# A macaron block with routed experts on one core: the stages placed anew, all inputs normalised first, weights' low parts on GpSimd

## The diff under test

- All four sequences are normalised and split before the first unit (before: two there, two in the middle of the first routed phase). Buffers for it grow from 2 to 4.
- The low parts of the eight experts' first weights are made by GpSimd, one subtraction each, ahead of its unit loop, instead of by VectorE. ScalarE makes a scaled float32 copy beside each high part for this.
- First weights are loaded ahead of second weights. The second biases go through a DRAM buffer into 2 partitions, and their product has 2 rows instead of 128.
- Every stage of router, attention and row transposes has a new place. TensorE and ScalarE now take stages in two places of each step, before and after the second product (or the copy of its rows). Some router functions of VectorE are cut in two, so that what another engine waits for comes first.
- Gathers run 8 routed tiles ahead instead of 7 units, weight copies 4 instead of 3, with 6 buffers for weights instead of 4. `KNOWN`, the step from which a phase's gathers may start, is 7, 19, 60, 90 instead of 4, 22, 58, 85.

The order of the units stays as it is (eight empty steps are added at the end).

```diff
...
+LAG = 2
+ORDER = [("S", 0, 0, 1), ("R", 0, 0, RT), ("R", 1, 0, RT), ("S", 1, 0, 1), ("R", 2, 0, RT), ("S", 2, 0, 1), 
+         ("R", 3, 0, RT), ("S", 3, 0, 1), ("none", 8)]
+UNITS, STEP = [], []
+NSTEP = 0
+for part, *which in ORDER:
+    added = [] if part == "none" else units_of(part, *which)
+    UNITS += added
+    STEP += range(NSTEP, NSTEP + len(added))
+    NSTEP += which[0] if part == "none" else len(added)
 NU = len(UNITS)
...
-PE_ATT = dict(att_tr={(0,): 2.1, (1,): 3.1}, qk={(0,): 3.5, (1,): 5.5}, v={(0,): 3.6, (1,): 5.6},
-              scores={(0, 0): 6.1, (0, 1): 6.2, (1, 0): 9.1, (1, 1): 9.2},
-              pt={(0, 0): 10.5, (0, 1): 10.7, (1, 0): 13.5, (1, 1): 13.7},
-              pv={(0, 0): 11.5, (0, 1): 11.7, (1, 0): 14.5, (1, 1): 14.7}, proj={(0,): 12.8, (1,): 16.1})
-ACT_ATT = dict(att_xn={(0,): 0.6, (1,): 1.6}, att_hi={(0,): 2.1, (1,): 3.1}, qk32={(0,): 3.5, (1,): 5.5},
-               exp={(0,): 9, (1,): 12},
-               pt32={(0, 0): 10.5, (0, 1): 10.7, (1, 0): 13.5, (1, 1): 13.7})
-DVE_ATT = dict(att_stats={(0,): 0.1, (1,): 0.3}, att_lo={(0,): 2.1, (1,): 3.1},
...
-B0, B1 = R0[0] + RT + 5, S0[1] + 9
...
-    ("place", 0): 1.5, ("final", 0): 3, ("gates", 0): 4, ("masks",): 9.2,
...
+PE_AT = {
+    ('tr', 1, 0): 1.01, ('tr', 1, 1): 1.015, ('pos', 0): 2.51, ('tr', 1, 2): 5.51, ('tr', 1, 3): 5.515,
+    ('idx', 0): 7.51, ('logits', 1): 7.52, ('turn_w',): 7.53, ('xtr', 0, 0): 7.54, ('xtr', 0, 1): 8.51,
...
+    ('scores', 0, 1): 42.51, ('v', 1): 43.01, ('xtr', 1, 7): 44.51, ('scores', 1, 0): 45.01, ('scores', 1, 1): 45.02,
+    ('pt', 0, 0): 46.01, ('pv', 0, 0): 46.51, ('pt', 0, 1): 46.52, ('xtr', 1, 8): 46.53, ('xtr', 1, 9): 46.54,
+    ('pt', 1, 0): 46.55, ('pv', 0, 1): 46.56, ('pv', 1, 0): 46.57, ('pt', 1, 1): 46.58, ('proj', 0): 46.59,
+    ('pv', 1, 1): 47.01, ('proj', 1): 48.51, ('tr', 2, 0): 50.01, ('tr', 2, 1): 50.015, ('xtr', 1, 10): 50.02,
+    ('xtr', 1, 11): 50.03, ('tr', 2, 2): 52.51, ('tr', 2, 3): 52.515, ('logits', 2): 52.52, ('pos', 2): 54.51,
+    ('idx', 2): 59.51, ('xtr', 2, 0): 61.51, ('xtr', 2, 1): 63.51, ('att_tr', 2): 63.52, ('xtr', 2, 2): 63.53,
...
+ACT_AT = {
+    ('tanh', 0): 3.01, ('w_hi',): 7.01, ('xevict', 0, 0): 7.02, ('xevict', 0, 1): 8.01, ('tanh', 1): 9.01,
...
+DVE_AT = {
+    ('lo', 2): 0, ('evict', 1, 0): 2.68, ('evict', 1, 1): 2.685, ('gap', 0): 3.16, ('lo', 3): 4, ('place', 0): 4.45,
+    ('tiles', 0): 7.31, ('final', 0): 7.42, ('evict', 1, 2): 7.48, ('evict', 1, 3): 7.485, ('wo',): 7.56,
+    ('masks',): 7.6, ('pick', 1): 7.94, ('gates', 0): 9.01, ('gap', 1): 9.1, ('w_lo',): 9.74, ('gates', 1): 10.43,
...
+POOL_AT = {
+    ('att_pow', 0): 36.67, ('att_pow', 1): 37.85, ('xres', 0): 38.81, ('xres', 1): 39.26, ('pow', 4): 47.71,
...
+SP_AT = {
+    ('attention',): 0, ('rows', 1): 4, ('load_y', 0): 34, ('rows', 2): 52, ('load_y', 1): 57, ('rows', 3): 81,
+    ('load_y', 2): 88, ('store', 0): 95, ('store', 1): 99, ('load_y', 3): 119, ('store', 2): 131, ('store', 3): 131.5,}
 SPLIT_HI_AT = {e: e // 2 for e in range(8)}
-SPLIT_LO_AT = {e: 2 + 2 * (e // 4) for e in range(8)}
-
-ROWS_AHEAD, WEIGHTS_AHEAD = 7, 3
-KNOWN = [4, 22, B0 + 22, B1 + 22]
+
+ROWS_AHEAD, WEIGHTS_AHEAD = 8, 4
+KNOWN = [7, 19, 60, 90]
...
+def ahead(r, by):
+
+    return max(STEP[ROUTED[max(r - by, 0)]], KNOWN[UNITS[ROUTED[r]].ph])
...
-        WR = 4
+        WR = 6
...
+        NR = 4
...
-        NORMS = [("pre", 0), ("pre", 1)] + [("pre" if s[0] == "stats" else "att", s[1]) for s in in_order(
+        NORMS = [("pre", b) for b in range(NBLK)] + [("pre" if s[0] == "stats" else "att", s[1]) for s in in_order(
...
             load_x(0)
             load_x(1)
-            load_w(SHARED)
+            load_w1(SHARED)
             load_x(2)
             load_x(3)
+            load_w2(SHARED)
+            store_biases()
             for e in range(E):
-                load_w(e)
-            for n in range(-1, NU + LAG):
+                load_w1(e)
+            load_biases()
+            store_rows(0)
+            for e in range(E):
+                load_w2(e)
+            for n in range(NSTEP):
                 extras(n)
-                for r, u in enumerate(ROUTED):
-                    if max(u - WEIGHTS_AHEAD, KNOWN[UNITS[u].ph]) == n:
+                for r in range(4 * RT):
+                    if ahead(r, WEIGHTS_AHEAD) == n:
...
+            def split_lo(e):
+                pool.wait_ge(w_scaled, e + 1)
+                pool.tensor_tensor(w1_part(e, 1), w1_raw[:, e].rearrange("p (c f) -> p c f", f=P), w1_part(e, 0),
+                                   ALU.subtract).then_inc(w1_split, 1)
...
+            inv_std("pre", 2)
+            inv_std("pre", 3)
+            for e in range(E):
+                split_lo(e)
+            for n in range(NSTEP + 1):
                 extras(n)
                 for r, u in enumerate(ROUTED):
-                    if u + LAG + 1 == n:
+                    if STEP[u] + LAG + 1 == n:
                         give_back(r)
-                for r, u in enumerate(ROUTED):
-                    if max(u - ROWS_AHEAD, KNOWN[UNITS[u].ph]) == n:
+                for r in range(4 * RT):
+                    if ahead(r, ROWS_AHEAD) == n:
...
-            for n in range(NU + LAG):
-                if n < NU:
-                    first_product(n)
-                if n >= LAG:
-                    second_product(n - LAG)
-                extras(n)
+            for n in range(NSTEP):
+                if n in UNIT_AT:
+                    first_product(UNIT_AT[n])
+                extras(n, 0)
+                if n - LAG in UNIT_AT:
+                    second_product(UNIT_AT[n - LAG])
+                extras(n, 1)
...
-            def split_hi(e, n):
+            def split_shared_hi():
+                act.wait_ge(w1_loaded[SHARED], 16)
+                act.activation(sw1[:, 0:FC, :], w1_raw[:, SHARED].rearrange("p (c f) -> p c f", f=P), ACT.Copy, scale=WS)\
+                    .then_inc(w_hi_done, 1)
+
+            def split_hi(e):
+
                 act.wait_ge(w1_loaded[e], 16)
-                to = sw1[:, 0:FC, :] if e == SHARED else w1_part(e, 0)
-                act.activation(to, w1_raw[:, e].rearrange("p (c f) -> p c f", f=P), ACT.Copy, scale=WS)\
-                    .then_inc(w_hi_done, 1)
+                act.activation(w1_part(e, 0), w1_raw[:, e].rearrange("p (c f) -> p c f", f=P), ACT.Copy, scale=WS)
+                act.activation(w1_raw[:, e], w1_raw[:, e], ACT.Copy, scale=WS).then_inc(w_scaled, 1)
...
-            split_hi(SHARED, 0)
-            act.wait_ge(b_loaded, 4 * 16)
-            act.wait_ge(dve_made, 2)
-            act.activation(wb2[0:64, :, :], b_raw[:, :, :], ACT.Copy).then_inc(b_hi_done, 1)
-            for n in range(NU + LAG):
-                if n < NU:
-                    gelu(n)
-                if n >= LAG and UNITS[n - LAG].routed:
-                    rows_out(n - LAG)
+            split_shared_hi()
+            for g in range(2, 4):
+                normalized("pre", g)
+                pre_hi(g)
+            for n in range(NSTEP):
+                if n in UNIT_AT:
+                    gelu(UNIT_AT[n])
+                extras(n, 0)
+                if n - LAG in UNIT_AT and UNITS[UNIT_AT[n - LAG]].routed:
+                    rows_out(UNIT_AT[n - LAG])
                 for e, at in SPLIT_HI_AT.items():
                     if at == n:
-                        split_hi(e, e + 1)
-                extras(n)
+                        split_hi(e)
+                extras(n, 1)
...
+            for b in range(2):
+                statistics("pre", b)
+            shift("pre", 0)
+            statistics("pre", 2)
+            shift("pre", 1)
             dve.wait_ge(gate_hi_done, 1)
             dve.scalar_tensor_tensor(gate_lo[:, :], bank(0)[:, 0:E], WS, gate_hi[:, :], ALU.mult, ALU.subtract)\
                 .then_inc(m_done[0], 1)
             moved(dve, 0)
             dve.sem_inc(gate_ready, 1)
-            for g in range(2):
-                pre_lo(g)
+            split_biases_lo()
+            pre_lo(0)
+            statistics("pre", 3)
+            shift("pre", 2)
+            pre_lo(1)
             for q in range(4):
                 evict_tokens(0, q)
-            split_lo(SHARED, 0)
+            split_shared_lo()
             pick_experts(0)
-            split_biases_lo()
-            for n in range(NU + LAG):
-                if n >= LAG and not UNITS[n - LAG].routed and UNITS[n - LAG].c == FC - 1:
-                    add_shared(n - LAG)
-                for e, at in SPLIT_LO_AT.items():
-                    if at == n:
-                        split_lo(e, e + 1)
+            shift("pre", 3)
+            for n in range(NSTEP):
+                if n - LAG in UNIT_AT and not UNITS[UNIT_AT[n - LAG]].routed and UNITS[UNIT_AT[n - LAG]].c == FC - 1:
+                    add_shared(UNIT_AT[n - LAG])
                 extras(n)
-            combine(3, 0)
-            combine(3, 1)
...
```

(101 more changed lines are left out.)

152 lines of the change are left out of this document (77 added, 75 removed).

## What the kernel has to compute

```python
def reference(x, ...):                       # x: (4, 512, 128) float32
    def attn(x, sink_bias, Wq, bq, Wk, bk, Wv, bv, Wo, bo):   # 8 heads of 16, 2 of keys and values, window 32
        q = (x @ Wq.T + bq).reshape(b, s, H, HD).transpose(0, 2, 1, 3)
        ...
        scores = jnp.where((j <= i) & (j > i - WIN), q @ k^T / sqrt(HD), FP16_MIN)
        m = jnp.maximum(scores.max(axis=-1, keepdims=True), sink_bias)
        e = jnp.exp(scores - m)
        attn = e / (e.sum(axis=-1, keepdims=True) + jnp.exp(sink_bias - m))
        return (attn @ v) @ Wo.T + bo
    def ffn(x, gate_w, W1, b1, W2, b2, sW1, sb1, sW2, sb2):   # 8 experts, 128 -> 512 -> 128, top 2, and a shared one
        probs = jax.nn.softmax(x_flat @ gate_w.T)
        top_w, sel = jax.lax.top_k(probs, 2)                  # combine: top_w over their sum
        h = gelu(einsum('th,ehf->tef', x_flat, W1) + b1)
        y = einsum('tef,efh->teh', h, W2) + b2
        out = einsum('teh,te->th', y, combine)
        return out + gelu(x_flat @ sW1 + sb1) @ sW2 + sb2
    x = x + 0.5 * ffn(layernorm(x))
    x = x + attn(layernorm(x))
    return x + 0.5 * ffn(layernorm(x))
```

## Baseline

| | |
|---|---|
| median of 3 runs | 415.49 us (413.89 to 416.33) |
| the profiled execution | 414.37 us, span 412.6 us |
| TensorE busy | 313.8 us (76%) |
| VectorE busy | 172.8 us (42%) |
| ScalarE busy | 238.2 us (58%) |
| GpSimd busy | 203.7 us (49%), of it 182.3 us in 184 indirect DMAs |
| mean granted TensorE clock | 0.897 of full speed |

### Its profile

One profiled execution on the slowest core, in us unless ns is written; L12 is line 12 of the kernel. 1 busy time (PEld: TensorE's weight loads), 2 busy tenths in 40 slices (PEclk: granted clock), 3 DMA queues, 4 the chain that ended last, 5 costly groups with the idle time before them and its releaser, 6 DMA issues.

```text
span 412.6 us, 10771 instructions
## 1 busy us (share of the span) xinstructions
PE 313.8 (76%) x3599; PEld 275.4 (67%) x3599; DVE 172.8 (42%) x624; ACT 238.2 (58%) x666; POOL 203.7 (49%) x221
## 2 busy tenths in 40 slices
PE   0744949599747778899549669879967699987992
PEld 0433949599647557889437657668867479976981
DVE  5893435600016367535472545864436522000004
ACT  5631587466744858596413388586955147856740
POOL 5006167777763876030405267550724175777610
PEclk9985969889996899998787959999997699989998
DMA  8924316446443244211133223241322066645241
GB/s 252 332 60 135 104 52 226 130 126 207 160 147 137 90 130 125 66 54 52 52 108 135 73 72 123 88 121 55 84 88 95 8 200 210 219 154 157 97 123 51
DMA packets 39172, 50.51 MB, mean 122 GB/s; under 512 B 5760, under 2 KB 23246, under 8 KB 39120
## 3 DMA queue, kind: packets, MB, share of 16 engines
q1 hardware_dynamic: 33152, 37.72, 26.7%
q0 software_dynamic: 5888, 12.07, 11.2%
q10 hardware_dynamic: 80, 0.03, 0.0%
HBM read 16.32 MB, written 9.18 MB: 62 GB/s over the span
## 4 chain that ended last, share of the span: by engine, by line
PE 39%; DVE 26%; issue 10%; POOL 10%; ACT 7%; DMA 7%; SPq 0%; DVEq 0%; ACTq 0%; POOLq 0%
PE y L562 9%; PE y L577 5%; POOL yd L450 4%; POOL xg L442 4%; PE m L741 4%; PE z L526 3%; DVE x L1135 3%; PE z L528 3%; PE z L527 3%; DVE mx L1196 2%; DVE stage L1171 2%; DMA xg<-xr,from_row 2%; DVE stats L1003 2%; POOL rstd L431 2%; DVE at_lane L1096 2%
## 5 line engine op out<-in xcount | busy, mean ns | idle before, releaser
L816 ACT ACTIVATE h<-z,w_tile 128x128 f32<-128x128 f32 x368 | 104.9, 370 | 37.7 <-PE z L528 35.4
L450 POOL DMA_INDIRECT yd<-ysb,to_row x92 | 92.0, 1000 | 63.4 <-ACT ysb L829 45.2
L442 POOL DMA_INDIRECT xg<-xr,from_row x92 | 90.3, 982 | 61.3 <-issue 35.0
L562 PE MATMUL y<-w,h 128*128 x736 | 110.4, 297 | 0.0
L562 PEld LDWEIGHTS y<-w,h 128*128 128x128 f32 x736 | 98.4, 207 | 1.3 <-issue 0.6
L526 PE MATMUL z<-xgt,w_tile 128*128 128x128 f16 x368 | 70.7, 227 | 22.6 <-issue 8.1
L528 PE MATMUL z<-xgt,w_tile 128*128 128x128 f16 x368 | 71.1, 228 | 0.0
L527 PE MATMUL z<-xgt,w_tile 128*128 128x128 f16 x368 | 71.0, 228 | 0.0
L526 PEld LDWEIGHTS z<-xgt,w_tile 128*128 128x128 f16 x368 | 37.6, 102 | 28.6 <-issue 27.2
L870 ACT ACTIVATE xgt<-m 128x512 f16<-128x512 f16 (+1 forms) x48 | 27.8, 578 | 31.9 <-PE m L623 27.1
L821 ACT ACTIVATE h<-z,sb 128x512 f32<-128x512 f32 x32 | 21.9, 688 | 39.7 <-PE z L599 39.6
(11 more groups left out here) (199 smaller groups left out, 492.5 us busy)
## 6 DMA issues: line engine op xcount, KB each, us to landing
w_tile<-w SPq DMA_DIRECT2D x92, 258.0 KB
stage<-yd SPq DMA_DIRECT2D x8, 512.0 KB, 3.9
stage<-in_L_ffn_W_dram SPq DMA_DIRECT2D x8, 256.0 KB, 6.3
w<-in_L_ffn_W_dram SPq DMA_DIRECT2D x8, 256.0 KB, 6.1
xr<-xs SPq DMA_DIRECT2D x8, 256.0 KB, 3.3
xg<-xr,from_row POOLq DMA_INDIRECT x92, 2.6
yd<-ysb,to_row POOLq DMA_INDIRECT x92, 2.7
x<-in_L_attn_x_dram SPq DMA_DIRECT2D x4, 256.0 KB, 4.5
```

What stands on the lines that cost most here:

```text
L442: pool.indirect_dma_start(out=xg[:, r % XR, :], out_offset=None, in_=xr[ph], in_offset=bass.IndirectOffsetOnAxis(ap=from_row[:, ph, i:i + ...
L450: pool.indirect_dma_start(out=yd[ph], out_offset=bass.IndirectOffsetOnAxis(ap=to_row[:, ph, i:i + 1], axis=0), in_=ysb[:, r % YR, :], in_o ...
L562: pe.matmul(to, h32[:, u % HB, c * P:(c + 1) * P], w2[:, bass.ds(e, 1), c, :].rearrange("p a d -> p (a d)"), start=(c == 0), stop=False, s ...
L816: op = act.activation(h32[:, u % HB, cols], z[:, u % 2, cols], ACT.Gelu, bias=bias[:, c:c + 1], scale=1 / WS)
```

## A guess before measuring

No engine was taken to bound the whole kernel: router and weights set the start, then GpSimd the pace. 415.5 - 8 (start) - 8 (late GpSimd wait) - 1.5 (attention) = 398 us, 80% between 382 and 413.

## On the chip

New time over old: 0.9264, so faster.

The kernel takes 385.95 us (median, 384.56 to 386.39) where it took 415.91 us beside it: a ratio of 0.9264, 95% interval 0.9194 to 0.9335, or 30 us less. The span of the profiled execution is 382.8 us after 412.6.

A forecast was written before the change was run, and what follows sets the result against it.

The forecast's parts named there:

- the two terms of 8 us: Start: GpSimd's fuller stretch saves 8 us net; late: 8 of GpSimd's 8.68 us wait ahead of phase 2's scatters come back.
- the term that the sum had as good as nothing for: Attention's new stage places: gains and new waits nearly cancel, 1.5 us for the better.
- The late hole on GpSimd: GpSimd's 8.68 us wait from 319.8 us for phase 3's rows; gathers moved from step 85 to 90 take back 8.
- The start: First gather near 34 us, some 2 us later; GpSimd's full stretch gives up to 10 us, less the 2, saving 8.
- The 420 us case: Massed stages make TensorE wait twice, low parts hold the first gather until 40 us; both gains gone, 5 us lost.

## Afterwards

### Why the prediction was right as a whole and wrong in its parts

**Direction and size.** The forecast was 398 us, in a range of 382 to 413; it is 385.95. Faster was right, and the gain was sized at 17.5 us where it is 30. That the range holds the result is in part luck: neither of the two terms of 8 us came about as it was reckoned, and the main cause was the term that the sum had as good as nothing for.

**The main cause: attention and router as a chain.** The prediction gave the new places in attention 1.5 us, gains and new waits nearly cancelling. That step failed. With every late stage (attention, the later two routers, the transposes of gathered rows, the combines, that is VectorE's additions of returned rows, and the gathers' first steps) put back and all else left changed, the kernel takes 416.37 us, as before: without these places nothing of the 30 us is left. With only the first half's late stages back it loses 12.9 us, with only the second half's attention and row transposes back 18.4. The chain runs from the combine of returned rows through normalisation, attention, normalisation and router to the next rows that can be gathered, twice, and what follows waits for it. From the first combine on TensorE's work is the same 231 us, and its time without work fell from 58.5 to 33.1 us. Three things are seen:

- Units of the feed-forward layers fill the router, in which TensorE used to wait. It works 25.29 of 26.4 us of the first half's router, where it worked 13.30 of 23.5; the two routers together hold 18 of the 25 us by which its time without work fell. With the first half's late stages put back the hole is there again (13.00 of 23.0 us).
- Attention is shorter in the first half: 58.7 us instead of 72.1 from the combine to its end, with 9 us less of TensorE's work in between and 4 us less without work. From the combine to the next rows it takes 85.1 us instead of 95.6, though the router is 2.9 us longer.
- The second half starts earlier. The combine of its first sequence stood behind the last shared unit's addition, 13 us after the rows of phase 2 were known; now it follows after 0.5 us. Of these 12.5 us about 6 reach the normalisation, as VectorE then waits 7.71 us for a power that GpSimd does behind eight gathers. Put back alone, the later start costs 9.8 us. With the second half's attention and row transposes put back too, the loss is 18.4, so the order of the stages behind the start holds about 8.6 us (10.5 by the marks in that trace).

The prediction looked for waits of one engine on another and counted the stages massed in one step as a danger. It should have asked how long the chain is, when it starts, and which units could stand in the stretches where TensorE waits for it.

**The late hole on GpSimd.** The prediction took back 8 of the 8.68 us that GpSimd waited ahead of scatters, as the weight copy hung on them. With the gathers' first steps put back the kernel loses 10.9 us, so the place does matter; that the size is near is chance, as two steps were wrong. The stretch in which GpSimd waits did not go: it is 7.77 us after. And the loss comes by another way: VectorE's combine waits 21.46 us for scatters that now stand behind eight gathers, and a shared result's addition queued behind it keeps TensorE from its bank (a part of the memory in which products are summed) for 10.6 us. Nor is it a gain that adds up: with the later first steps and the later slot product (TensorE's product that tells which rows to gather) as the only late changes, the kernel takes 421.97 us, 5 us above the kernel before.

**The start.** The prediction had 8 us from it: the first gather near 34 us, and GpSimd at full pace in 40 to 60 us, eight more instructions of 1.25 us. The pace came (16 instructions instead of 8), but the count was misread. Two of the eight before were powers of the normalisation, and six gathers had begun ahead of 40 us, where the changed kernel has begun one. By 60 us it has begun 16 indirect DMAs against 12, four more or about 5 us, and the first combine comes 4.1 us sooner. The first gather starts at 39.22 us. VectorE's router has work on the other two sequences in between and waits 2.39 us for TensorE's position product; it reads that at 24.25 us instead of 20.11. From there it is 15.0 us to the gather instead of 12.0, as GpSimd's subtractions slow VectorE by more than VectorE saves. The low parts on GpSimd were expected to cost 2 us: moved back to VectorE, the first gather comes at 39.60 us and the kernel takes 386.09, no difference. With the late places undone none of the early gain reaches the end.

**The other side.** The 420 us case had the low parts hold the first gather until 40 us. It came at 39.22, but the low parts were not the reason, as it comes no sooner without them on GpSimd. It also had TensorE waiting in the step in which attention's stages are massed, step 46, said to hold no unit. That step does have its unit, a routed tile, and behind its products TensorE works attention's stages and row transposes from 159.88 to 170.28 us with waits below 0.7 us. In 118 to 204 us its only wait above 1.5 us is one of 4.1 us for gathered rows.

**What stays open.** The parts are not additive: 12.9 and 18.4 us already make up the 30, and the gathers' first steps hold 10.9 of the changed kernel's time beside them. Which stages of the first half count, how much the filled routers give by themselves, and whether the early part helps once the late places are there, were not tried.

### What to carry to other kernels

Where a chain of dependent stages is woven into a stream of independent units, measure the chain from its first to its last stage, and let it start as soon as its input is there, ahead of unit work that isn't needed for it, with the small steps that other engines do for it (here 7.71 us went by as one stood behind eight gathers); then move units from between its stages into the stretches where TensorE waits for it. An engine's order is part of this: a stage that waits for a DMA holds up what stands behind it, also the small addition that frees a bank for TensorE. A place that costs 11 us when it is undone need not be worth anything alone, so such parts are tested from both sides.

### What the runs showed of the hardware

GpSimd's subtractions of 128x512, 1.16 us each, slow some of VectorE's instructions beside them. A conversion of 128x16 takes 1.07 us instead of 0.17, a product with a 128x64 result 0.99 instead of 0.23, and 16 comparisons 4.59 instead of 2.69. With the subtractions off GpSimd all are back at 0.17, 0.23 and 2.69. A reduction beside them is not slowed:

```profile
24.51 2.27 POOL L511 TENSOR_TENSOR w<-stage,w 128x512 f16<-128x512 f32 x2 [0.38 <-ACT stage L907]
```

```profile
24.76 0.99 DVE L1161 TENSOR_TENSOR based<-tiles,tri 128x64 f32<-128x64 f32 x1
25.78 0.22 DVE L1163 TENSOR_REDUCE base<-based 128x8 f32<-128x64 f32 x1
```

The Trainium skill, page "SBUF — State Buffer", section "SBUF: two separate sides", says that VectorE and GpSimd share one pair of ports as an exclusive lock held for a whole instruction, which VectorE needs in its faster modes or with two inputs from SBUF. The trace agrees: the product of two inputs begins inside the first of two subtractions and ends at 25.75 us, just behind that subtraction's end at about 25.64 (half of the 2.27 us); the surplus of a small conversion, 0.90 us, lies within the length of one; and the reduction with its single input, inside the second, takes the 0.22 us that it takes without subtractions.

The mean granted clock was 0.80 and 0.77 in the two routers before, while TensorE worked little more than half the time, and it is 0.94 and 1.00 after, where it works nearly all of it. Stretches of 2 us in and before the first router of the kernel before show two levels, 1.0 and 0.5 of full speed (2.4 and 1.2 GHz):

```profile
188.00:190.00 2.00, 2.00 (x18) 2.00 (x16) 1.90 (x6) 1.89 (x8) 0.81 (x1) 0.51 0.01 4
198.00:200.00 2.00, 0.00 (x0) 0.00 (x0) 0.10 (x1) 1.79 (x5) 1.60 (x2) 1.00 0.10 33
202.00:204.00 2.00, 1.29 (x27) 0.93 (x27) 1.00 (x6) 0.43 (x2) 1.70 (x2) 0.50 0.52 164
212.00:214.00 2.00, 0.00 (x0) 0.00 (x0) 1.96 (x12) 0.00 (x0) 0.00 (x0) 1.00 1.04 361
216.00:218.00 2.00, 1.21 (x17) 1.07 (x18) 1.67 (x7) 0.00 (x0) 0.00 (x0) 0.50 0.00 0
```

Twice the clock fell behind a stretch in which TensorE did nothing (198 to 200 and 212 to 216 us). But at 188 to 190 us it was at the lower level on average while TensorE worked throughout, as it had in the 2 us ahead, so idle stretches are not all that counts. What the clock gave of the 30 us was not measured.
